# Second retention stage of a fused transformer kernel: the score bank is copied by ScalarE and multiplied by the decay on GpSimd for seven of sixteen quarters

**Trace summary.** One profiled execution on the slowest core, in us unless ns is written; L12 is line 12 of the kernel. 1 busy time (PEld: TensorE's weight loads), 2 busy tenths in 40 slices (PEclk: granted clock), 3 DMA queues, 4 the chain that ended last, 5 costly groups with the idle time before them and its releaser, 6 DMA issues.

```text
span 451.5 us, 11646 instructions
## 1 busy us (share of the span) xinstructions
PE 380.6 (84%) x4698; PEld 253.4 (56%) x4698; DVE 317.9 (70%) x757; ACT 254.5 (56%) x423; POOL 112.9 (25%) x193
## 2 busy tenths in 40 slices
PE   1989788856669888899999999999896876999997
PEld 0666556635224444455555555555553444889996
DVE  4457454685877687999999999999568997543322
ACT  1355336153014556777777777777865585544442
POOL 3242829246150020100000000000104846321000
PEclk9999988998555698999999999999999999999999
DMA  8988492833881042245444444443323000000000
GB/s 243 362 300 242 156 281 58 298 97 86 298 181 53 22 102 74 70 98 124 116 98 108 121 113 98 102 118 94 97 76 93 1 2 2 0 1 3 12 1 12
DMA packets 31093, 49.83 MB, mean 110 GB/s; under 512 B 6480, under 2 KB 20120, under 8 KB 29144
## 3 DMA queue, kind: packets, MB, share of 16 engines
q1 hardware_dynamic: 30480, 48.84, 38.1%
q10 hardware_dynamic: 432, 0.20, 0.5%
q0 software_dynamic: 128, 0.06, 0.1%
HBM read 36.97 MB, written 12.12 MB: 109 GB/s over the span
## 4 chain that ended last, share of the span: by engine, by line
PE 48%; DVE 31%; ACT 8%; issue 7%; POOL 3%; DMA 2%; SPq 0%; DVEq 0%; ACTq 0%; POOLq 0%
DVE tC L1494 19%; PE ps L1315 7%; PE ps L2396 6%; PE ps L2379 6%; PE ps L1269 5%; ACT arena L1473 3%; PE ps L1298 3%; PE ps L363 3%; PE ps L403 3%; PE ps L375 2%; PE ps L379 2%; DMA arena<-in_ctx_t 2%; DVE arena L709 2%; DVE arena L734 1%; ACT arena L1438 1%
## 5 line engine op out<-in xcount | busy, mean ns | idle before, releaser
L1494 DVE TENSOR_REDUCE tC<-ps 128x1 f32<-128x512 f32 x256 | 161.2, 684 | 27.4 <-PE ps L1269 27.1
L1473 ACT ACTIVATE arena<-ps 128x1024 f32<-128x1024 f32 x128 | 129.7, 1024 | 39.6 <-PE ps L1298 36.7
L1315 PE MATMUL ps<-arena 128*9 128x128 f32 x2048 | 82.9, 281 | 6.6 <-ACT arena L1473 6.1
L1269 PE MATMUL ps<-arena 64*128 64x512 bf16 x256 | 67.6, 418 | 2.7 <-DVE tC L1494 2.6
L1298 PE MATMUL ps<-arena 64*128 64x128 bf16 x1024 | 58.1, 223 | 0.3 <-DVE arena L822 0.3
L1315 PEld LDWEIGHTS ps<-arena 128*9 128x9 f32 x2048 | 43.9, 91 | 24.0 <-ACT arena L1473 11.6
L1298 PEld LDWEIGHTS ps<-arena 64*128 64x128 bf16 x1024 | 41.4, 97 | 13.9 <-issue 3.0
L1269 PEld LDWEIGHTS ps<-arena 64*128 64x128 bf16 x256 | 18.0, 94 | 38.2 <-issue 21.9
L1603 POOL TENSOR_TENSOR tC<-tC 128x4 bf16<-128x4 f32 x16 | 3.4, 211 | 140.4 <-DVE tC L1498 140.4
L2429 ACT ACTIVATE arena<-ps,EC 128x256 f32<-128x256 f32 x64 | 26.0, 474 | 22.0 <-PE ps L2379 22.0
L2495 DVE SCALAR_TENSOR_TENSOR xN<-ps,small,xN 128x128 f32<-128x128 f32 x32 | 9.8, 347 | 31.2 <-PE ps L2396 31.1
(11 more groups left out here) (276 smaller groups left out, 569.4 us busy)
## 6 DMA issues: line engine op xcount, KB each, us to landing
k_parts_d<-arena SPq DMA_DIRECT2D x4, 1536.0 KB, 7.2
arena<-k_parts_d SPq DMA_DIRECT2D x32, 192.0 KB
v_units<-arena SPq DMA_DIRECT2D x4, 1152.0 KB, 10.2
arena<-v_units SPq DMA_DIRECT2D x16, 288.0 KB, 6.6
arena<-in_ctx_t SPq DMA_DIRECT2D x8, 512.0 KB, 6.6
arena<-in_ctx SPq DMA_DIRECT2D x8, 512.0 KB, 8.9
arena<-k_parts_d SPq DMA_DIRECT2D x32, 128.0 KB
arena<-in_w SPq DMA_DIRECT2D x16, 256.0 KB, 3.7
```

Source lines behind the costliest of these rows:

```text
L1269: pe.matmul(bank(ring_bank("chunk", c)), q_of(n, 0)[rows, g_, :], k_slot[u][rows, g_, k_ * BANK:(k_ + 1) * BANK], start=True, stop=True).t ...
L1315: m = pe.matmul(ps[32 * h_:32 * h_ + PV_COLS, 6 * BANK:6 * BANK + 128], v_slot[u][:, kt * HQ * PV_COLS + h_ * PV_COLS:kt * HQ * PV_COLS + ...
L1473: act.activation(p_ring[k2 % 4], ps[:, 2 * BANK * (k2 % 2):2 * BANK * (k2 % 2) + 2 * BANK], ACT.Exp).then_inc(sem("exp1"), 1)
L1494: v.tensor_reduce(chunk_max[n % 2][:, at:at + 1], bank(ring_bank("chunk", c)), AX.X, ALU.max, negate=True).then_inc(sem("max_taken"), 1)
```

**Timings so far.**

| | before |
|---|---|
| median of 3 runs | 449.82 us |
| the profiled execution, its own time | 453.36 us |
| its span | 451.5 us |
| PE (TensorE matmul) busy in the span | 380.6 us, 84% |
| DVE (VectorE) busy | 317.9 us, 70% |
| ACT (ScalarE) busy | 254.5 us, 56% |
| POOL (GpSimd) busy | 112.9 us, 25% |
| PE, DVE, ACT, POOL busy from 372.0 to 387.5 us | 11.14, 11.17, 9.03, 11.04 us |

**Computes.**

```python
scores = jnp.einsum('bhqd,bhkd->bhqk', q, k) * SCALE
eq = _heads(hs @ Weq.T + beq)
ek = _heads(hs @ Wek.T + bek)
decay = jnp.exp(-DECAY * jnp.abs(pos[:, None] - pos[None, :]))
esc = jnp.einsum('bhqd,bhkd->bhqk', eq, ek) * (1.0 / math.sqrt(HD)) * decay
attn = jax.nn.softmax(scores + ENT * esc, axis=-1)
...
ctx = jnp.einsum('bhqk,bhkd->bhqd', attn, mixed)
out = ctx @ Wo.T + bo
```

**Change tried.** For the odd quarters 3, 5, ... 15 the e bank is copied to SBUF by ScalarE (`e_copy_act`), and the product with the decay is taken in place by GpSimd (`decays_pool`), one call for each pair from the second on, ahead of the two subtractions of a pair. VectorE keeps the products of quarters 0, 1 and of all even ones. The SBUF tile for the products grows from two to three banks. TensorE's wait before the e scores is put on both of the new signals.

```diff
--- before.py
+++ after.py
@@ -1625,7 +1625,7 @@
             assert at_ <= Q_AT
             return got
 
-        (q2T, eq2T, kx, ekx, v2T, s_sum, p2T, e_dec, mix9, raw2, amp_w, o2_all, o2_T, vb_n, sup_a, sup_b) = carve_at(AT_L1A, [512, 512, 2048, 2048, 512, SUMS * BANK, 1024, 1024, B * H * 9, 512, 1024, 512, 512, 512,
+        (q2T, eq2T, kx, ekx, v2T, s_sum, p2T, e_dec, mix9, raw2, amp_w, o2_all, o2_T, vb_n, sup_a, sup_b) = carve_at(AT_L1A, [512, 512, 2048, 2048, 512, SUMS * BANK, 1024, 3 * BANK, B * H * 9, 512, 1024, 512, 512, 512,
                                512, 512])
         p2 = arena[:, Q_AT + 4 * Q_WORDS:Q_AT + 4 * Q_WORDS + 4 * BANK]
         xT2_w = arena[:, UNITS * KEYS:UNITS * KEYS + 1024]
@@ -1784,7 +1784,10 @@
             if k % 2 == 0:
                 pe.wait_ge(*at("g_eq", g))
                 pe.wait_ge(sem("g_ekx"), 4 * g + 4)
-            after(pe, "c_dec", 2 * k)
+            if k > 0:
+                pe.wait_ge(sem("c_dec"), k + 1)
+            if k > 1:
+                pe.wait_ge(sem("c_ecp"), k - 1)
             for i_ in range(2):
                 rows = slice(32 * (2 * (k % 2) + i_), 32 * (2 * (k % 2) + i_) + 32)
                 pe.matmul(bank(E_AT + i_), of(eq2T, b)[rows], ekx_v[rows, b, :, :].rearrange("p h k -> p (h k)"),
@@ -1969,6 +1972,13 @@
                 act.activation(ekx_v[:, lo:hi, h_, :], b3(g_slot("ek", g, n, S)), ACT.Identity,
                                scale=mask4[:, h_:h_ + 1], bias=bek4[:, h_:h_ + 1]).then_inc(sem("g_ekx"), 1)
 
+        def e_copy_act(act, k):
+
+            act.wait_ge(sem("c_e"), 2 * k + 2)
+            if k > 1:
+                act.wait_ge(sem("c_sum"), 2 * k - 2)
+            act.activation(e_slot(2 * k + 1), bank(E_AT + 1), ACT.Copy).then_inc(sem("c_ecp"), 1)
+
         def exps2_act(act, n):
             act.wait_ge(sem("c_sub"), n + 1)
             after(act, "c_pt", n - 3)
@@ -1998,12 +2008,15 @@
         def l1a_act(act):
             g_sin_act(act, 0)
             g_out_act(act, 1)
+            e_copy_act(act, 1)
             for k in range(1, PAIRS):
                 if k >= 2:
                     turned_p_act(act, 2 * k - 4)
                 if k in (4, 6):
                     t_raw_act(act, (k - 4) // 2)
                 exps2_act(act, 2 * k - 2)
+                if k < PAIRS - 1:
+                    e_copy_act(act, k + 1)
                 if k in (5, 7):
                     t_norm_act(act, (k - 5) // 2)
                 if k == 4:
@@ -2125,21 +2138,37 @@
             v.tensor_tensor(b3(sup_b[:, cols_]), b3(sup_slot(g, 1)), bc_mid(row("mix_b_rolled"), hi - lo), ALU.add
                             ).then_inc(line("g_s2"), 1)
 
-        def decays_dve(v, k):
-
-            for n in (2 * k, 2 * k + 1):
+        def e_slot(n):
+
+            at_ = 1 + n // 2 % 2 if n % 2 else 0
+            return e_dec[:, at_ * BANK:(at_ + 1) * BANK]
+
+        def decays_dve(v, *quarters):
+
+            for n in quarters:
                 v.wait_ge(sem("c_e"), n + 1)
                 after(v, "c_sum", n - 1)
-                v.tensor_tensor(b3(e_dec[:, (n % 2) * BANK:(n % 2 + 1) * BANK]), b3(bank(E_AT + n % 2)),
+                v.tensor_tensor(b3(e_slot(n)), b3(bank(E_AT + n % 2)),
                                 bc_mid(const("decay"), 4), ALU.mult).then_inc(sem("c_dec"), 1)
+
+        def decays_pool(g, k):
+
+            g.wait_ge(sem("c_ecp"), k)
+            g.tensor_tensor(b3(e_slot(2 * k + 1)), b3(e_slot(2 * k + 1)), bc_mid(const("decay"), 4), ALU.mult
+                            ).then_inc(sem("c_pdec"), 1)
 
         def sums_dve(v, k):
             for n in (2 * k, 2 * k + 1):
                 v.wait_ge(sem("c_s"), n + 1)
-                v.wait_ge(sem("c_dec"), n + 1)
+                if n < 2:
+                    v.wait_ge(sem("c_dec"), n + 1)
+                elif n % 2 == 0:
+                    v.wait_ge(sem("c_dec"), k + 2)
+                else:
+                    v.wait_ge(sem("c_pdec"), k)
                 after(v, "c_exp", n - SUMS + 1)
                 v.tensor_tensor(s_sum[:, (n % SUMS) * BANK:(n % SUMS + 1) * BANK], bank(S_AT + n % 2),
-                                e_dec[:, (n % 2) * BANK:(n % 2 + 1) * BANK], ALU.add).then_inc(sem("c_sum"), 1)
+                                e_slot(n), ALU.add).then_inc(sem("c_sum"), 1)
 
         def maxima_dve(v, *quarters):
             for n in quarters:
@@ -2193,7 +2222,7 @@
                             ).then_inc(line("t_xn2"), 1)
 
         def l1a_dve(v):
-            decays_dve(v, 0)
+            decays_dve(v, 0, 1)
             for k in range(PAIRS):
                 sums_dve(v, k)
                 if k == 0:
@@ -2211,7 +2240,7 @@
                     t_norm4_dve(v, 0)
                     t_res_dve(v, 1)
                 if k + 1 < PAIRS:
-                    decays_dve(v, k + 1)
+                    decays_dve(v, 2 * k + 2)
                 if k > 0:
                     maxima_dve(v, 2 * k)
                     if k == PAIRS - 1:
@@ -2309,6 +2338,8 @@
                     t_root4_pool(g, 0)
                     t_root_pool(g, 1)
                     t_gain_pool(g, 1)
+                if k < PAIRS - 1:
+                    decays_pool(g, k + 1)
                 subtracts_pool(g, 2 * k)
                 if k == PAIRS - 1:
                     t_root4_pool(g, 1)
```

**Estimate beforehand.** VectorE was taken to limit the middle of the stage, and a chain through GpSimd its start. From 449.8 us, plus 2.7 at the start, minus 1.1 in the middle: 451.4 us, 8 in 10 between 448.6 and 454.4 us.

**After the run.** New time over old: 1.0196, so slower.

The changed kernel takes 457.9 us (median of 4 runs, 456.25 to 460.58), the kernel before 450.6 us (median of 4). The ratio is 1.0196, 95% interval 1.0157 to 1.0235: slower by 2.0%, about 8.8 us. The interval has 2% inside it, so whether the loss is over 2% isn't settled. One slow execution of the kernel before, 457.2 us, counts in its median and not in the ratio.

What follows compares the result with a forecast made beforehand.

Steps and rivals of the forecast that it cites:

- GpSimd's root start 1.7 us later: Start of the stage: the first GpSimd product waits for a ScalarE copy, precedes two subtractions and delays the root 1.7 us.
- the second product add 1.0 us: Start of the stage: the second GpSimd product stands right before the subtractions of 351.48 us and adds 1.0 us.
- 2.7 us on the path: Start of the stage: the delays of the first two GpSimd products together, 2.7 us, counted in full as loss.
- 1.04 us, the time of a subtraction of that shape: Seven new GpSimd products: about 1.04 us each, if they cost what subtractions of the same size cost.
- VectorE give back 1.1 us in the middle: Middle, 355.6 to 372.0 us: four products off VectorE, 2.6 us at most, but ScalarE stops the gain at about 1.1 us.
- ScalarE's busy time, 15.3 us: Middle of the stage: ScalarE's 12.89 us of work plus 2.4 us for four copies, 15.3 us, limits the gain.
- the last product, late in the stage: Late in the stage: the last product roughly fits into GpSimd's waits, counted as nothing.
- a loss of over 2% would need a delay in every pair: Whole stage: slower by over 2% needs some 1.2 us of delay in each of seven pairs; chance 0.04.
- ScalarE's copies holding up the turned quarters: In every pair: ScalarE's copies might hold up the turned quarters each time, making part of an over 2% loss possible.

**Why the prediction was wrong.**

The prediction was 451.4 us, a loss of 1.6 us, within 448.6 and 454.4; measured were 457.9 us, a loss of about 8.8 us by the ratio. Its direction was right and its size was too small by more than 6 us.

The stage is the second retention attention, measured from VectorE's last reciprocal of the cross attention to the first matmul of the experts. It works on 16 score tiles of 128x512, called quarters, in pairs 0 to 7. The "sums" of a pair are VectorE's additions of scores and decayed e scores. All numbers of the stage are from one trace of each kernel.

The main cause of the measured outcome: at the start of the retention stage GpSimd's instructions run in program order on the chain that sets the time (root, four mixing operations, subtractions, then ScalarE's exponential, TensorE's turns and scores, VectorE's sums). The first two new products, one of which also waits for a ScalarE copy, were put into that order. The subtractions of quarters 2 and 3 came 3.0 us later, TensorE waited 3.33 us for the work behind them where it had waited 1.49, and its granted clock, 1.00 all through the stage before, was at 0.50 from 345 to 358 us, which made the rest of the chain longer again. Of the 8.1 us that the stage grew by (44.2 to 52.3 us), 4.9 were made up to the sums of pair 3. With the change made for these two pairs alone the stage grew from 44.2 to 50.9 us, of the 52.3 us of the whole change; with it made for the five other pairs alone it took 45.7 us. With the whole change, and TensorE kept at work by added matmuls of zeros, the clock stayed at 1.00 for the first 35 us of the stage and it took 48.7 us, so the clock's part is some 3.6 of the 8.1 us. Why the clock fell at 345 us isn't shown: the idle of TensorE ahead of it, 1.8 us, is no longer than one of 2.0 us in the kernel before, behind which it stayed at 1.00.

Point by point:

- The prediction had GpSimd's root start 1.7 us later and the second product add 1.0 us, together 2.7 us on the path. Right as far as it went: the root came 1.8 us later, the subtractions behind the second product 3.0 us later. The 0.3 us come mostly from the product, which takes 1.27 us on GpSimd where 1.04 us, the time of a subtraction of that shape, had been assumed. The Trainium skill ("GPSIMD Engine Reference", "4.1 Engine selection") warns of elementwise operations with two inputs on GpSimd, about half as fast as on VectorE; 1.27 us against the 0.68 us that VectorE takes here for the same product, read from PSUM, agree.
- The step that failed: the 2.7 us were carried over unchanged to VectorE's sums of pair 3, as if the rest of that chain kept its length; the sum put a lower clock at nothing, and so the copy in front of TensorE's work. It took 12.39 - 8.26 = 4.1 us from the subtractions to the sums before, and 17.28 - 11.25 = 6.0 us after. The 1.9 us are the ScalarE copy in front of the copy of a turned quarter, 0.5 us, and TensorE at half its clock, 1.4 us (with the clock held by the zeros it was 15.88 - 11.26 = 4.6 us). The delay at the sums of pair 3 was 4.9 us. The profile before showed no fall of the clock here, but it did show TensorE idle for 4.9 of the 12.4 us from the start of the stage to these sums.
- The prediction had VectorE give back 1.1 us in the middle, where ScalarE's work stops the gain. The sign was wrong. From the sums of pair 3 to those of pair 7 the kernel took 20.05 us before and 22.71 after. With the later five pairs changed alone, at a clock of 1.00, it was 20.55 us: VectorE had 1.95 us less to do, and waited for TensorE's scores, which waited for ScalarE. The estimate added up ScalarE's busy time, 15.3 us, and left out where the copies stand: in front of the work that TensorE waits for. In the other 2.2 us of the 22.71 the clock has the larger part: it was at 0.50 up to 358 and from 365 to 368.5 us, and with it at 1.00 by the zeros in all but the last 1.4 us of this stretch, the whole change took 21.1 us, 1.6 less.
- The prediction counted nothing for the last product, late in the stage. From the sums of pair 7 to the first expert matmul it was 11.74 us before and 12.29 after, 0.55 us more. The last product stands in front of the subtractions of pair 6, which began 1.6 us ahead of the sums of pair 7 before and 1.0 us ahead after. With the later five pairs changed alone, at a clock of 1.00, it was 12.29 us too.
- The sum as measured: 4.9 us to the sums of pair 3, 2.7 us to those of pair 7, 0.55 us behind them, together 8.1 us.
- The prediction held that a loss of over 2% would need a delay in every pair. A loss of 2.0% came without one, by the start and the clock. It had named ScalarE's copies holding up the turned quarters as a possible part of such a loss, and they did: by 0.5 us at the start, and at one place in the middle by a wait of VectorE of 1.41 us.

What stays open: a kernel with the change for pair 2 alone took 1.0188 times the kernel before, as much as the whole change, while the one trace of it has only 3.9 us more in the stage. The same holds for ScalarE's copies alone, with 1.0128 and 2.5 us. Part of the time lies ahead of the stage: the traces reach its start anywhere between 336.8 and 343.2 us, in code that no kernel here changes. So the share of a single product or copy in the time, unlike its share in one trace, is not settled.

**What to carry to other kernels.**

Before work is moved to an engine that looks idle (GpSimd was busy 25% here), look in its program order at what stands behind the new instruction and whether that is on the chain: 1.27 us that nobody waited for delayed the chain by 2.3 us. Work taken off the busiest engine pays only if what feeds that engine comes sooner too; here the copies delayed the feeder, and 2 us of relief became 0.5 us of loss. And where TensorE has waits like those of 1.5 to 2 us here, price a longer wait with the matmuls behind it at the lower clock as well.

**What the runs showed of the hardware that was not expected.**

- Small delays grew by TensorE's clock: up to the sums of pair 3, 1.2 us of GpSimd's order became 2.3 us, and a copy of 0.6 us in front of TensorE's work became 1.3 us. In six of the eight traces the granted clock went from 1.00 to 0.50 within the first 13 us of the stage (in the one with the added zeros only behind 35 us, in that of the kernel before not at all), and a score matmul of 32x512 f32 took 1.06 us there in place of 0.59, four turns 1.09 in place of 0.63.
- Whether it falls isn't fixed by the instructions of a stretch or by the idle ahead of it. In the kernel with the change for pairs 3 to 7 the instructions of the start are those of the kernel before, with the same TensorE idle of 2.0 us; its trace had a mean of 0.96 in the stage, with the clock at 0.50 from about 344 to 347 us, and that of the kernel before stayed at 1.00.
- The lower clock can last: in the kernel after it held from 345 to 358 us, though TensorE was busy from 352.2 us on. The Trainium skill ("TensorE: Matmul & The Clock Gate", "HAM oscillation — how this bites in real kernels") describes a matmul kernel that is throttled again in each of its waits for DMA. This trace agrees in that the falls repeat: the second came at 365 us behind an idle of 1.4 us. It differs in that not each wait brings one: behind an idle of 2.0 us, up to 376.3 us, the clock stayed at 1.00.
- A product of 128x512 f32 with a constant broadcast along the middle axis takes 1.27 us on GpSimd, a subtraction of that size, with its second operand broadcast along the inner axis, 1.04 us.
